# Cached keys brought in transposed by DMA from step 17 on, in an attention stack on one core

**Trace summary.** One profiled execution on the slowest core, in us unless ns is written; L12 is line 12 of the kernel. 1 busy time (PEld: TensorE's weight loads), 2 busy tenths in 40 slices (PEclk: granted clock), 3 DMA queues, 4 the chain that ended last, 5 costly groups with the idle time before them and its releaser, 6 DMA issues.

```text
span 1270.4 us, 27989 instructions
## 1 busy us (share of the span) xinstructions
PE 1247.0 (98%) x7378; PEld 1080.3 (85%) x7378; DVE 1016.3 (80%) x2225; ACT 757.1 (60%) x2012; POOL 854.0 (67%) x1109
## 2 busy tenths in 40 slices
PE   8998999999999999999999999999999999999998
PEld 7886888888888888888888888888888888888877
DVE  5764778888888888887888888888888888887752
ACT  4433666666666666666666666666666666666631
POOL 4964766777766777766777766777766777766621
PEclk8998999999999999999999999999999999999999
DMA  7323332232332223232232232232232233231101
GB/s 262 116 94 112 112 96 73 85 94 85 90 95 74 86 92 88 87 95 70 87 95 84 91 95 71 86 95 84 91 95 72 85 95 91 84 90 55 48 9 58
DMA packets 52302, 113.39 MB, mean 89 GB/s; under 512 B 10026, under 2 KB 20530, under 8 KB 52274
## 3 DMA queue, kind: packets, MB, share of 16 engines
q1 hardware_dynamic: 38258, 76.95, 18.1%
q0 software_dynamic: 12288, 33.57, 10.2%
q10 hardware_dynamic: 1728, 2.52, 0.6%
HBM read 106.71 MB, written 6.30 MB: 89 GB/s over the span
## 4 chain that ended last, share of the span: by engine, by line
PE 87%; POOL 4%; DVE 3%; issue 2%; DMA 2%; SPq 1%; ACT 1%; POOLq 0%; ACTq 0%; DVEq 0%
PE SP L73 11%; PE SP L75 11%; PE SP L74 11%; PE PP L1422 10%; PE MB L75 7%; PE MB L74 7%; PE MB L73 7%; PE MA L73 6%; PE MA L75 6%; PE MA L74 6%; PE SP L1386 3%; PE SP L1379 2%; POOL WL L154 1%; DMA Wraw<-in_W 1%; PE MB L1394 1%
## 5 line engine op out<-in xcount | busy, mean ns | idle before, releaser
L165 POOL DMA_INDIRECT KV<-in_kv_cache,rows x256 | 253.6, 991 | 112.2 <-issue 61.8
L757 ACT ACTIVATE PH<-PP 128x512 fp32r<-128x512 f32 x320 | 190.2, 596 | 202.9 <-PE MA L75 104.4
L523 POOL TENSOR_SCALAR S<-S,rinv 128x640 f32<-128x640 f32 x256 | 204.7, 800 | 131.9 <-DVE rinv L1047 131.8
L746 ACT ACTIVATE S<-S,nbias,rstd 128x640 f32<-128x640 f32 x256 | 234.7, 917 | 12.3 <-DVE nbias L1041 12.3
L1032 DVE CUSTOM_DVE_ANT_0 S<-SP,mask 128x640 f32<-128x640 f32 x256 | 209.2, 817 | 33.2 <-PE SP L75 25.1
L1051 DVE TENSOR_TENSOR PL<-PP,PH 128x512 fp32r<-128x512 f32 x320 | 217.7, 681 | 17.8 <-ACT PH L757 11.6
L1041 DVE SCALAR_TENSOR_TENSOR nbias<-mx,rstd 128x1 f32<-128x1 f32 x256 | 188.5, 736 | 2.5
L1422 PEld LDWEIGHTS PP<-ident,S 128*128 128x128 f32 x1280 | 155.4, 140 | 36.1 <-DVE PL L1051 1.9
L1422 PE MATMUL PP<-ident,S 128*128 128x128 f32 x1280 | 181.4, 272 | 1.3 <-DVE PL L1051 1.3
L73 PE MATMUL SP<-KTP,QTP 128*128 128x320 f32 x512 | 169.5, 331 | 2.8 <-DVE KTP L1023 1.6
L74 PE MATMUL SP<-KTP,QTP 128*128 128x320 f32 x512 | 158.9, 310 | 0.0
(11 more groups left out here) (211 smaller groups left out, 2966.9 us busy)
## 6 DMA issues: line engine op xcount, KB each, us to landing
X<-x_parts SPq DMA_DIRECT2D x64, 512.0 KB, 4.0
Wraw<-in_W SPq DMA_DIRECT2D x63, 320.0 KB, 3.3
mask<-mask_rows SPq DMA_DIRECT2D x64, 128.0 KB, 3.3
KV<-in_kv_cache,rows POOLq DMA_INDIRECT x256
x_parts<-KTP SPq DMA_DIRECT2D x12, 256.0 KB, 2.2
out<-resid SPq DMA_DIRECT2D x8, 256.0 KB, 2.0
tabs<-in_W SPq DMA_DIRECT2D x6, 320.0 KB, 5.6
tabs<-in_W ACTq DMA_DIRECT2D x6, 256.0 KB, 5.6
```

What stands on the lines that cost most here:

```text
L165: pool.indirect_dma_start(v["KV"][:, half, t, :], None, v["kv_cache"], bass.IndirectOffsetOnAxis(ap=v["rows"][:, half, t:t + 1], axis=0))\
L523: pool.tensor_scalar(S[:, j.half, h, :], S[:, j.half, h, :], rinv[:, j.half, h:h + 1], 1.0, ALU.mult, ALU.mult).then_inc(probs, 1)
L746: act.activation(s, s, ACT.Exp, bias=nbias[:, j.half, h:h + 1], scale=rstd[:, j.half, h:h + 1], accum_out=rsum[:, j.half, h:h + 1]).then_i ...
L757: act.activation(P_parts(t)[0], pT_banks[t % 2], ACT.Copy).then_inc(p_high, 1)
```

**Starting point.**

- median of the runs: 1269.88 us
- the profiled execution, and its span: 1272.2 us, 1270.4 us
- busy: PE, PEld, DVE, ACT, POOL: 98%, 85%, 80%, 60%, 67% of the span
- same, 600 to 700 us: 100.00, 86.89, 86.83, 64.77, 71.89 us of 100
- granted TensorE clock, 600 to 700 us: 1.00
- SyncE's and ScalarE's DMA queue (q1): 38258 packets, 76.95 MB, 18.1% of 16 engines
- GpSimd's DMA queue (q0): 12288 packets, 33.57 MB, 10.2%
- chain that ended last: PE 87%, POOL 4%, DVE 3%, issue 2%, DMA 2%, SPq 1%, ACT 1%

**Reference program.**

```
# x (8,128,512); 32 query heads in 8 groups, D = 128; 64 pages of 32 keys; 16 pages for each batch
q, k, v = x @ Wq.T, x @ Wk.T, x @ Wv.T           # heads of 128
q, k = rope(rmsnorm(q, q_w), pos), rope(rmsnorm(k, k_w), pos)
kc = k_cache[block_table].reshape(8, 512, 8, 128) # (batch, key, group, feature)
vc = v_cache[block_table].reshape(8, 512, 8, 128)
k_all, v_all = concat([kc, k], axis=1), concat([vc, v], axis=1)   # 640 keys
scores = q . k_all / sqrt(128), cached keys from cache_seqlens on masked
x = x + (softmax(scores) @ v_all) @ Wo.T
```

**Modification.**

`SWITCH` is 16, `HKT` 6. The host gives, beside the old array of key and value rows, the keys of the last six groups page by page with the feature as the outer index (`k_pages`: 64 pages of 6 x 128 x 32 floats, 96 KB), and the values alone (`v_cache`). In steps 1 to 15 SyncE reads each of the 128 entries of the page table and copies that page within HBM into `kT_pages`, in the batch's order: 10, 11 and 11 pages in steps 1 to 3, then 8 a step. Steps 16 and later load the keys of the step after next from there into the key half of `KV`, with four DMAs whose contiguous runs are 32 floats. ScalarE and VectorE make the two parts from this SBUF tile in place of the PSUM bank. The gathers bring the values alone, and the wait of the query transposes for the keys' low part (`kT_split`) becomes one for the last step's `qT_split`. The first loop is split in two, so that the late form has a body of its own.

```diff
+SWITCH = 16
+HKT = HK - SWITCH // B
...
+        page_no = sb("page_no", [1, B * NPP], I32)
...
+        kT_pages = nc.dram_tensor("kT_pages", (B * NPP, HKT * D * PSIZE), FP32).ap()
...
-        pool.indirect_dma_start(v["KV"][:, half, t, :], None, v["kv_cache"],
+        pool.indirect_dma_start(v["KV"][:, half, t, D if late else 0:2 * D], None, v["v_cache" if late else "kv_cache"],
...
-    with eng.Fori(PEELED // 2, (N_IT - PEELED) // 2) as m:
+    with eng.Fori(PEELED // 2, SWITCH // 2) as m:
         for c in range(2):
             body(Step(m, c))
+    if between:
+        between()
+    with eng.Fori(SWITCH // 2, (N_IT - PEELED) // 2) as m:
+        for c in range(2):
+            body(Step(m, c, True))
...
+    def k_raw(j):
+        return KV[:, j.half, 0:KCT, 0:D]
...
+            def copy_pages(b, slots):
+                for s in slots:
+                    page = sp.value_load(v["page_no"][0:1, bass.ds(b * NPP + s, 1)], min_val=0, max_val=PAGES - 1)
+                    sp.dma_start(v["kT_pages"][bass.ds(b * NPP + s, 1), :].rearrange("a (x n) -> (a x) n", x=16),
+                                 v["k_pages"][bass.ds(page, 1), :].rearrange("a (x n) -> (a x) n", x=16))\
+                        .then_inc(pages_copied, 16)
+
+            def load_kT(j):
+                ge(sp, kT_split, j.n - 1)
+                of = v["kT_pages"].rearrange("(b s) (g d k) -> b s g d k", s=NPP, g=HKT, d=D)
+                for t in range(KCT):
+                    sp.dma_start(k_raw(j)[:, t, :].rearrange("p (q k) -> p q k", k=PSIZE),
+                                 of[bass.ds(j.batch, 1), t * P // PSIZE:(t + 1) * P // PSIZE,
+                                    bass.ds(j.group - SWITCH // B, 1), :, :].rearrange("b s g d k -> d (b s g) k"))\
+                        .then_inc(kT_loaded[j.half], 16)
+
+            def first_turned():
+                sp.wait_ge(pages_copied, 16 * B * NPP)
+                load_kT(Step(0, SWITCH + 1))
...
                 if i.at(2).exists:
                     load_mask(i.at(2))
+                    if i.late:
+                        load_kT(i.at(2))
+                if i.fixed and i.n < PEELED:
+                    some = [(1 + s // NPP, s % NPP) for s in range(2 * NPP)][(0, 10, 21)[i.n - 1]:(10, 21, 32)[i.n - 1]]
+                    if i.n == 1:
+                        sp.wait_ge(pages_listed, 16)
+                    for b, s in some:
+                        copy_pages(b, (s,))
+                elif not i.late:
+                    copy_pages((i.m + 1) % B, range(i.c * NPP // 2, (i.c + 1) * NPP // 2))
...
-            def gather_kv(j):
-                wait_apart(pool, kT_done, j.n - 1, passed)
+            def gather_kv(j, late):
+                if not late:
+                    wait_apart(pool, kT_done, j.n - 1, passed)
...
-            def kT(j):
-                act.wait_ge(kT_done, j.n + 1)
+            def kT(j, late=False):
+                if late:
+                    act.wait_ge(kT_loaded[j.half], 16 * KCT * (j.pair - SWITCH // 2 + j.half))
+                else:
+                    act.wait_ge(kT_done, j.n + 1)
                 if j.at(-2).exists:
                     act.wait_ge(scored, REP * (j.n - 1))
-                act.activation(KTP[:, j.half, 0, 0:L], turn_bank, ACT.Copy).then_inc(kT_high, 1)
+                act.activation(by_tile(KTP[:, j.half, 0, 0:L]), k_raw(j) if late else by_tile(turn_bank), ACT.Copy)\
+                    .then_inc(kT_high, 1)
...
-            def q_transpose(j):
+            def q_transpose(j, late=False):
                 pe.wait_ge(q_roped, j.n + 1)
-                pe.wait_ge(kT_split, j.n + 1)
+                if late:
+                    pe.wait_ge(qT_split, j.n)
+                else:
+                    pe.wait_ge(kT_split, j.n + 1)
...
-                if ahead.exists:
+                if ahead.exists and not now.late:
                     k_transpose(ahead)
```

More of the change, by code:

```diff
@@ L80, in f32, with build @@
     return ap.bitcast(FP32)
-def build(nc, x, xT, W, a1, b1, a3, b3, bcat0, bias3, kv_cache, table, q_w, k_w, inv_freq, ids, out):
+def build(nc, x, xT, W, a1, b1, a3, b3, bcat0, bias3, kv_cache, k_pages, v_cache, pages, table, q_w, k_w, inv_freq, ids, out):
     ctx = ExitStack()
@@ L157, in build, with gather @@
         program(nc, sem, locals())
-def gather(pool, v, j, half, rows_copied, kv_loaded):
+def gather(pool, v, j, half, rows_copied, kv_loaded, late=False):
     pool.tensor_copy(v["rows"][:, half, :], v["key_rows"][:, bass.ds(j * KCT, KCT)]).then_inc(rows_copied, 1)
@@ L170, with __init__ @@
 class Step:
-    def __init__(self, m, c):
+    def __init__(self, m, c, late=False):
         self.m, self.c = m, c
@@ L176, in __init__ @@
         self.n = 2 * m + c
+        self.late = self.n >= SWITCH if self.fixed else late
         self.half = c % 2
@@ L180, in at @@
     def at(self, dj):
-        return Step(self.m, self.c + dj)
+        return Step(self.m, self.c + dj, self.late)
     @property
@@ L193, in group, with over_steps @@
         return self.n // B
-def over_steps(eng, body):
+def over_steps(eng, body, between=None):
     for n in range(1, PEELED):
         body(Step(0, n))
-    with eng.Fori(PEELED // 2, (N_IT - PEELED) // 2) as m:
+    with eng.Fori(PEELED // 2, SWITCH // 2) as m:
         for c in range(2):
             body(Step(m, c))
+    if between:
[3 more added lines that the diff above has]
+            body(Step(m, c, True))
     for n in range(N_IT - PEELED, N_IT - 1):
@@ L236, in program @@
     kv_loaded = (kv_loaded0, kv_loaded1)
+    pages_listed, pages_copied, kT_loaded0, kT_loaded1 = (sem(f"k_{n}") for n in ("listed", "copied", "loaded0", "loaded1"))
+    kT_loaded = (kT_loaded0, kT_loaded1)
     names = ("mask_loaded0 mask_loaded1 x_loaded0 x_loaded1 w_loaded w_high w_split v_high v_split q_proj kv_proj "
@@ L313, in kv_tile, with by_tile @@
         return KV[:, j.half, :, :]
+    def k_raw(j):
+        return KV[:, j.half, 0:KCT, 0:D]
+    def by_tile(t):
+        return t.rearrange("p (t k) -> p t k", t=KCT)
     def batch_row(j):
@@ L437, in beginning @@
                 load_rows(3)
+                sp.dma_start(v["page_no"][:, :], v["pages"]).then_inc(pages_listed, 16)
                 sp.dma_start(last_ids[:, :], v["ids"][B:2 * B].rearrange("(a n) -> a n", a=1)).then_inc(last_ids_in, 16)
@@ L465, in _ @@
             beginning()
-            over_steps(sp, step)
+            over_steps(sp, step, first_turned)
             sp.wait_ge(last_ids_in, 16)
             sp.wait_ge(w_split, N_IT - PEELED + 1)
-            sp.wait_ge(kT_done, N_IT - 1)
+            sp.wait_ge(kT_split, N_IT - 1)
             for b in range(B):
@@ L486, in split_piece @@
                 v["low_part"](WL[:, bass.ds(c, WPIECE)], WH[:, bass.ds(c, WPIECE)], Wraw[:, :]).then_inc(w_split, 1)
-            def gather_kv(j):
-                wait_apart(pool, kT_done, j.n - 1, passed)
+            def gather_kv(j, late):
+                if not late:
+                    wait_apart(pool, kT_done, j.n - 1, passed)
                 wait_apart(pool, v_split, j.n - 1, passed)
-                gather(pool, v, j.n, j.half, rows_copied, kv_loaded)
+                gather(pool, v, j.n, j.half, rows_copied, kv_loaded, late)
             def rope_sums(j, at, n, read, summed):
@@ L528, in step @@
                 if ahead.exists and (i.c != 0 or not i.fixed):
-                    gather_kv(ahead)
+                    gather_kv(ahead, now.late)
                 if ahead.exists:
@@ L785, in step @@
                     q_squares(ahead)
-                    kT(ahead)
+                    kT(ahead, now.late)
                 if now.exists:
@@ L1009, in k_norm, with kT @@
                                   ALU.mult, ALU.mult).then_inc(k_ready, 1)
-            def kT(j):
+            def kT(j, late=False):
                 dve.wait_ge(kT_high, j.n + 1)
-                dve.tensor_tensor(KTP[:, j.half, 1, 0:L], turn_bank, f32(KTP[:, j.half, 0, 0:L]), ALU.subtract)\
+                hi, lo = (by_tile(KTP[:, j.half, part, 0:L]) for part in range(2))
+                dve.tensor_tensor(lo, k_raw(j) if late else by_tile(turn_bank), f32(hi), ALU.subtract)\
                     .then_inc(kT_split, 1)
@@ L1486, in step @@
                 if ahead.exists:
-                    q_transpose(ahead)
+                    q_transpose(ahead, now.late)
                 if last.exists:
@@ L1773 @@
         .reshape(HK * PAGES * PSIZE, 2 * D),
+        "k_pages": np.ascontiguousarray(a["L2_cond_k_cache"][:, :, HK - HKT:].transpose(0, 2, 3, 1)).reshape(PAGES, -1),
+        "v_cache": np.ascontiguousarray(a["L2_cond_v_cache"].transpose(2, 0, 1, 3)).reshape(HK * PAGES * PSIZE, D),
+        "pages": np.ascontiguousarray(a["itok_Bx16_0_63"].reshape(1, B * NPP)),
         "table": np.ascontiguousarray(a["itok_Bx16_0_63"].reshape(B, KCT, P // PSIZE).transpose(2, 0, 1))
```

**After the run.** The edit cost 11.5% of the run time.

The changed kernel takes 1417.19 us (median of 4 runs, 1413.13 to 1419.5) against 1269.72 us (1269.27 to 1271.07) for the kernel before beside it: ratio 1.1155, 95% interval 1.1137 to 1.1174. Its profiled span is 1417.6 us, 147.2 us more than before.

What follows compares the result with a forecast made beforehand. The prediction took TensorE to bound the steady part, at 17.3 us a step. It summed 1270 - 27 (gain) + 60 (copies) + 15 (small runs) = 1318 us and predicted 1315 us, range 1250 to 1400 us.

Steps and rivals of the forecast that it cites:

- the forecast mechanism: Steps 1 to 15: page copies on SyncE delay the next weight piece, which ScalarE takes in order ahead of TensorE's probability copies.
- the copies, +60 us: Steps 1 to 15, SyncE: 8 to 11 page copies ahead of the weight piece add 4 to 5 us a step.
- The issue time: SyncE, steps 1 to 15: 1.0 us a copy, moving the weight piece's issue from 714.71 to about 722.7 us.
- the slack of 2.8 us: Steps 1 to 15: the weight piece could land 2.8 us later before ScalarE had to wait for it.
- The further slack on ScalarE: Steps 1 to 15: perhaps 1 us more of delay absorbed on ScalarE, beyond 2.8 us.
- The small runs, +15 us: Late steps: the weight piece queues behind a key load of 2048 packets of 128 bytes, losing part of the gain.
- The gain, -27 us: TensorE from pair 17 on: 47 steps without four key transposes each save 0.55 to 0.6 us.

**Why the prediction was right in direction and too small.**

**The main cause.** The kernel got slower since SyncE issues the page copies ahead of the next step's weight piece, and ScalarE, which takes that piece in order, stood still for it, 147.2 us in all against 5.3 before; TensorE stood still behind ScalarE. With the same copies issued right behind the piece the kernel took 1262.56 us in place of 1417.19. This was the forecast mechanism, at the forecast place and in the forecast 15 steps.

**The term that was mis-sized: the copies, +60 us.** They cost 154 us, 10.3 a step where 4 to 5 were forecast. Three parts:
- The issue time, which is the step that failed first. A copy was priced at 1.0 us, from eight reads of a value with one DMA each in the prologue (7.99 us). In the loop, with a page index and two addresses worked out in registers, eight took 11.04 us without the read ahead of the first; the 10 and 11 of the first three steps took 12.35 to 13.90 us. From mask to piece it is 12.9 us in place of 0.8, so eight copies delayed the piece by 12.1 us, 1.5 each, in place of 8. Less the slack of 2.8 us this gives the 9.3 us that ScalarE was seen to wait, where 5.2 were forecast. The DMA instruction of a copy took 533 ns against 333 in the prologue (medians); how the rest splits over the reads and the register work was not tested.
- The further slack on ScalarE, forecast at perhaps 1 us, was there: of 9.36 us, 8.02 arrived at TensorE (121.0 us over 15 steps).
- The clock was left out. After the stop of 8.02 us TensorE ran at a granted clock of 0.50 for 3.5 us, and a sequence that takes 1.91 us took 3.55. Over the first 6 us after each of the 15 stops the granted clock averaged 0.51 to 0.75, and what it lacked to 1.00 adds up to 34.7 us. By this estimate the clock accounts for the 33 us, 2.2 a step, that are left of the 154 beyond the 121. The Trainium skill, TensorE: Matmul & The Clock Gate, section What's actually happening, says that the throttled state is the default and that activity releases it; the trace agrees, with 0.50 right after the stop that ended at 245.41 us and 1.00 from 249 us on.

**Issue or traffic.** The forecast put the cost on SyncE's issue and not on the bytes. With copies of 16 KB in place of 96 KB the kernel still took 1408.02 us (one run), and eight of them held SyncE for 11.32 us, so that held. The Trainium skill, DMA: Bandwidth & Descriptors, section Anatomy of one DMA — SWDGE (gpsimd) path, says that DMA engines do not wait on semaphores, and that any such wait happens at the issuing sequencer before dispatch. The trace fits this, with a sequencer that was late because it was busy issuing copies: the piece was issued at 238.86 us, 12.9 us after the mask, and landed 3.8 us later.

**The small runs, +15 us: not there.** The late loads of 2048 runs of 128 bytes a step were priced at 30 to 55 ns a packet, from a queue mean of 96 ns at 2 KB. With the copies left out and the same number of short loads, the queue's busy time was 1295 us of engine time more than before (24.7% of 16 x 1258.7 less 18.1% of 16 x 1270.4) for 99266 more packets: 13 ns each. In the changed kernel a load of 64 KB landed in 2.4 us, the weight piece behind it in 3.0, and from 577 to 1170 us ScalarE waited for neither. The Trainium skill names in DMA: Bandwidth & Descriptors, section Specifications, 512 bytes as the least for line rate; no run here has the same loads in longer runs, but with the DMA engines 35% busy (600 to 700 us) the short ones held up nothing.

**The gain, -27 us: -8.** Taking 47 times four key transposes from TensorE was to give 0.55 to 0.6 us a step and gave 0.19 (17.35 to 17.16); without any copies the whole kernel gained 0.9%. TensorE came earlier to the transpose of the new key, and waited there, 0.45 us in a late step near 729 us, for VectorE, whose work ahead of that was not made less: the keys' low part costs it 0.67 us as before, from SBUF in place of PSUM. With the copies behind the piece, the 13 late steps without this wait took 16.70 to 16.83 us, against 17.30 for most steps before, about the whole gain forecast, and the 29 with it 17.11 us and more. Making the low part last moved the wait to the next value product and left the steps at 17.04 us in the mean. So the step that failed is that TensorE was priced as if it alone bounded the step: waits for VectorE, busy 87% of the time before, kept two thirds of the gain. Whether VectorE's amount of work or the order of it makes them stays open, as no run took work from it.

So the sum was 1270 - 27 + 60 + 15 and should have been 1270 - 8 + 154 + 0 = 1416. The upper end of the range, 1400 us, lay too low mainly for two of these reasons, the issue time of a copy and the clock.

**What to carry to other kernels.**

Put what is new on a queueing engine behind the transfers that others take in order in the same step, and cost it by its issue time: 11 to 14 us of copies a step cost 154 us in all in one place in the order and about 2 in another. A stall of an in-order engine is paid once the slack is used up, here 8.02 us of 9.36, and again in TensorE's clock. Take the price of an issue from a DMA of the same kind, with the same work on its addresses. Before crediting a full gain for work taken from the busiest engine, look at the next wait behind it: here waits for an engine 87% busy kept two thirds of it.

**What the runs showed of the hardware that was not expected.**

- SyncE needed about 1.5 us for a DMA whose page is read from SBUF in a loop (12.1 us of delay for 8, of which 11.04 from the first DMA on), whether it moved 96 KB or 16 KB (11.32 us); a plain DMA took it 0.33.
- Runs of 128 bytes from HBM to SBUF took about 13 ns of one DMA engine each (worked out above), and 512 of them landed in 2.4 us.
- ScalarE's rounding copy of 128x512 took 657 ns from SBUF and 597 from PSUM; VectorE's subtraction of the same size took 671 and 670.
